# 24 of 49 tiles from stored blocks, built 9 steps apart; both planes in one 512-column product; bf16 lane numbers for the weighted picks; three row buffers, the last two stores by GpSimd

## What was changed

- Stored tiles: 24 instead of 22, so passes 1 to 4 have 25 sparse tiles and 150 steps instead of 27 and 162. Their blocks are built in pass 0, one tile in 9 steps instead of 10, with 12 instead of 8 one-hot buffers and a shorter sorting sequence. Pass 1 sorts 13 further tiles instead of 15, pass 3 sorts 12 as before. Pass 0 keeps 8 and pass 5 keeps 13 weighted tiles.
- In passes 2 to 4 one product of 512 columns takes both planes, into two halves of a PSUM bank; VectorE adds the halves. Pass 1 keeps two products.
- The picks of passes 0 and 5 compare with a bf16 iota instead of a float32 one. In the sorting, the product before the rank reduction is written in the order in which the reduction reads it.
- New rows rotate through three buffers instead of two. The last two tiles' planes of a pass are stored by GpSimd, ahead of its first gathers.

```diff
@@ -1366,28 +1367,35 @@
 RING = (SLOTS + MORE) // GC
 RS = D + 4
 CW = 3 * WT
-DENSE = [t for t in range(NT - 2) if t * 22 // (NT - 2) != (t + 1) * 22 // (NT - 2)]
+STORED = 24
+DENSE = [t for t in range(NT - 2) if t * STORED // (NT - 2) != (t + 1) * STORED // (NT - 2)]
 ND = len(DENSE)
 DENSE_PASSES = (1, 2, 3, 4)
-WEIGHTED = {0: DENSE[1:16:2], 5: sorted(DENSE[1::2] + DENSE[6:16:8])}
+WEIGHTED = {0: DENSE[1:16:2], 5: sorted(DENSE[1::2] + DENSE[6:7])}
 SPARSE = [[t for t in range(NT) if t not in (DENSE if k in DENSE_PASSES else WEIGHTED[k])] for k in range(PASSES)]
 GROUPS = [GT * len(SPARSE[k]) for k in range(PASSES)]
 GBASE = [sum(GROUPS[:k]) for k in range(PASSES + 1)]
 DSTEPS = GT * (len(SPARSE[1]) - 2)
-BINNED = [(0, t) for t in DENSE] + [(1 if j < 15 else 3, t) for j, t in enumerate(SPARSE[1])]
-BIN_AT = [10 * i for i in range(ND)] + [3 + 11 * (i % 15) for i in range(NT - ND)]
+APART = 9
+SORTED1 = 13
+SHORT = {0: 0, 1: 2, 2: 4, 3: 5, 4: 6, 5: 7, 6: 9, 8: 10, 9: 11}
+BINNED = [(0, t) for t in DENSE] + [(1 if j < SORTED1 else 3, t) for j, t in enumerate(SPARSE[1])]
+BIN_AT = [APART * i for i in range(ND)] + [3 + 11 * (i % SORTED1) for i in range(NT - ND)]
 BUILT = [(0, t) for t in DENSE] + [(5, t) for t in WEIGHTED[5]]
 PACE = GT * (NT - len(WEIGHTED[5])) // len(WEIGHTED[5]) - 1
-BUILD_AT = [10 * i for i in range(ND)] + [PACE * i for i in range(len(WEIGHTED[5]))]
+BUILD_AT = [APART * i for i in range(ND)] + [PACE * i for i in range(len(WEIGHTED[5]))]
 SUMMED = [(k, t) for k in (0, 5) for t in WEIGHTED[k]]
 NB = 13
-OXN = 8
+OXN = 12
 OWN = 3
 QN = 7
 QA = 4
 QB = [NT * n // QN for n in range(QN + 1)]
 HEAD = QB[QA]
-TAIL = 8
+HEAD_PACE = (4, 1, 1, 1, 1, 6, 7, 7)
+TAIL = len(HEAD_PACE)
+HEAD_AT = [x for x, n in enumerate(HEAD_PACE) for _ in range(n)]
+assert len(HEAD_AT) == HEAD
 AW = max(b - a for a, b in zip(QB, QB[1:])) * P // 4
 XB = sorted({b for a, e in zip(QB, QB[1:]) for b in (a, (a + e + 1) // 2)} | {NT})
 XN = len(XB) - 1
@@ -1396,17 +1404,19 @@
 RP = 2 * D
 HST = RP + 2
 PL = NT * HST
+HNB = 3
+LASTP = 2
 PLANE_AT = [0, D]
 RBG = -(-NT // 3)
 BIN = 64
 BC = 26
-STOREB = 24
+STOREB = 21
 MCR = 120
 PACK_AT = [1 + 25 * i // 8 for i in range(len(SPARSE[5]))]
-LASTB = {0: 28, 5: 7 + PACE}
+LASTB = {0: 26, 5: 7 + PACE}
 OFFSETS = [dict(Z=1, T=2, L=3, A=4, F=5, Q=6, F2=7, N=8, R=9, S=10)] + \
     [dict(O=-1, Z=1, T=2, H=3, L=4, F=5, Q=6, F2=7, R=8, S=9)] * 2 + \
-    [dict(O=-1, Z=1, T=2, H=3, L=4, X=4, F=5, Q=6, F2=7, Q2=8, F3=9, N=10, R=11, S=12)] + \
+    [dict(O=-1, Z=1, T=2, H=3, L=4, X=4, F=5, Q=6, F2=7, Q2=8, F3=9, N=9, R=10, S=11)] + \
     [dict(O=-1, Z=1, T=2, L=3, F=4, GT=5, G=6, LG=7), dict(Z=1, T=2, L=3, F=4, Q=5, F2=6, N=7)]
 STEPS = [GROUPS[k] + max(9, *OFFSETS[k].values()) for k in range(PASSES)]
 
@@ -1439,7 +1449,12 @@
             last = dense_step((i + 1) * NT - 1)
         else:
             last = BUILD_AT[BUILT.index((k, q))] + LASTB[k]
-        ends.append((last + (2 - last) % GT, q, "dense" if k in DENSE_PASSES else "weighted", i))
+        if k in DENSE_PASSES:
+            taken = {e for e, *_ in ends}
+            last = next(e for e in itertools.count(last) if e % GT in (1, 3) and e not in taken)
+        else:
+            last += (2 - last) % GT
+        ends.append((last, q, "dense" if k in DENSE_PASSES else "weighted", i))
     assert len({e for e, *_ in ends}) == NT
     return sorted(ends)
 
...
@@ -1623,8 +1638,9 @@
         s_dq = sem("dense_parts_done")
         s_rl = [sem(f"plane_rows{j}_loaded") for j in range(3)]
         s_low = sem("low_parts_made")
-        s_hn = [sem(f"new_rows{j}_stored") for j in range(2)]
-        s_pl = [sem(f"new_planes{j}_stored") for j in range(2)]
+        s_hn = [sem(f"new_rows{j}_stored") for j in range(HNB)]
+        s_pl = [sem(f"new_planes{j}_stored") for j in range(HNB)]
+        s_pp = [pool_sem(f"last_planes{j}_stored") for j in range(HNB)]
         s_hs = [sem(f"own_rows{j}_loaded") for j in range(2)]
         s_acc = [sem(f"second_outputs{j}_loaded") for j in range(len(ACC_PARTS) - 1)]
         s_pick = sem("pick_groups_built")
...
@@ -1764,7 +1780,9 @@
         SLOP, SHIP = bank(7, HCH, 288), bank(7, HCH, 320)
         BCNT = scratch(NT)
         BSUM = scratch(NT)
-        MVF = scratch(WT * BC * 5 // 2, bf16).rearrange("p (k f c) -> p k f c", f=5, c=BC)
+        MVFR = scratch(WT * BC * 5 // 2)
+        MVF = MVFR.bitcast(bf16).rearrange("p (k f c) -> p k f c", f=5, c=BC)
+        RANKS = MVFR[:, 0:WT * NT].rearrange("p (k s) -> p k s", k=WT)
         BINS = [scratch(4 * BC).rearrange("p (f c) -> p f c", f=4) for _ in range(2)]
 
         S0 = BB
...
@@ -1940,10 +1958,21 @@
 
         def rows_stored(j, m):
 
-            return 16 * sum(n // NT == 4 for n in range(j, m, 2))
-
-        def planes_stored(j, m):
-            return 16 * len(range(j, m, 2))
+            return 16 * sum(n // NT == 4 for n in range(j, m, HNB))
+
+        def by_pool(m):
+
+            return m % NT >= NT - LASTP
+
+        def wait_planes(e, m, at=range(HNB)):
+
+            for j in at:
+                late = sum(by_pool(n) for n in range(j, m, HNB))
+                early = len(range(j, m, HNB)) - late
+                if early:
+                    e.wait_ge(s_pl[j], 16 * early)
+                if late:
+                    e.wait_ge(s_pp[j], 16 * late)
 
         def nth(k, q):
             return k * NT + q
...
@@ -2023,11 +2052,11 @@
             return [pos for pos in range(NB) if pos * steps // NB == n]
 
         def one_hot_places(u, n):
-            return places(n - 11, 10) if BUILT[u][0] == 0 else places(n - 4, PACE)
+            return places(n - 9, APART) if BUILT[u][0] == 0 else places(n - 4, PACE)
 
         def weighted_places(u, n):
 
-            return places(n - 13) if BUILT[u][0] == 0 else places(n - 5, PACE)
+            return places(n - 11) if BUILT[u][0] == 0 else places(n - 5, PACE)
 
         def weighted_bank(u, pos):
             return 4 + (2 * ((NB * u + pos) % 2) if BUILT[u][0] == 5 else 0)
@@ -2050,7 +2079,8 @@
 
         def bin_step(k, g):
 
-            return [(b, g - BIN_AT[b]) for b, (of, _) in enumerate(BINNED) if of == k and 0 <= g - BIN_AT[b] <= 11]
+            return [(b, SHORT.get(g - BIN_AT[b], -1) if k == 0 else g - BIN_AT[b])
+                    for b, (of, _) in enumerate(BINNED) if of == k and 0 <= g - BIN_AT[b] <= 11]
 
         def compaction(c):
 
...
@@ -2171,8 +2200,10 @@
             def store_planes(k, p):
                 q = tile_at(k, p)
                 m = new_row(k, p)
+                if by_pool(m):
+                    return
                 sp.wait_ge(s_low, m + 1)
-                sp.dma_start(planes[k + 1][q * P:(q + 1) * P, :], new_row_at(m, RP)).then_inc(s_pl[m % 2], 16)
+                sp.dma_start(planes[k + 1][q * P:(q + 1) * P, :], new_row_at(m, RP)).then_inc(s_pl[m % HNB], 16)
 
             def load_own(k, p):
                 q = tile_at(k, p)
...
@@ -2367,12 +2396,16 @@
 
             for k in range(5):
                 if k:
-                    for j in range(2):
-                        pool.wait_ge(s_pl[j], planes_stored(j, k * NT))
+                    for p in range(NT - LASTP, NT):
+                        m = new_row(k - 1, p)
+                        q = tile_at(k - 1, p)
+                        pool.wait_ge(s_low, m + 1)
+                        pool.dma_start(planes[k][q * P:(q + 1) * P, :], new_row_at(m, RP)).then_inc(s_pp[m % HNB], 16)
+                    wait_planes(pool, k * NT)
                 for g in range(GROUPS[k]):
                     gather(k, g)
 
-            for j in range(2):
+            for j in range(HNB):
                 pool.wait_ge(s_hn[j], rows_stored(j, 5 * NT))
             pool.wait_ge(s_idx, 1)
             for c in range(MCR):
@@ -2432,7 +2465,9 @@
                     slot = n % RING * GC + i
                     c = g % GT * GC + i
                     pe.wait_ge(s_slot[slot], slot_count(k, n, slot))
-                    if k in DENSE_PASSES:
+                    if k in DENSE_PASSES and k > 1:
+                        last = mm(bank(j % 2, RP), slot_pick(k, slot), slot_row(k, slot, 0, RP), start=c == 0, stop=c == WT - 1)
+                    elif k == 1:
                         for m in range(2):
                             w = D + 2 if k == 1 and m == 1 else D
                             last = mm(bank(j % 2, w), slot_pick(k, slot), slot_row(k, slot, PLANE_AT[m], w),
@@ -2459,7 +2494,9 @@
                             pe.wait_ge(s_clean, 3)
                         pe.wait_ge(s_rl[r % 3], 16 * (r // 3 + 1))
                     at_block = e % XA * XW + (t - XB[x]) * P
-                    for m in range(2):
+                    if k > 1:
+                        last = mm(bank(5 + n % 2, RP), WIDE[:, at_block:at_block + P], plane(0, t, RP), start=t == 0, stop=t == NT - 1)
+                    for m in range(2 if k == 1 else 0):
                         w = D + 2 if k == 1 and m == 1 else D
```

(58 more changed lines are left out.)

## What the kernel has to compute

```python
edge_index = stack([src, dst])
x = layernorm(x + L0(x, src, dst, edge_weight))      # pass 0: segment_sum(w * x[src], dst)
x = layernorm(x + L1(x, edge_index))                 # passes 1 to 3: three GIN layers
#   agg = segment_sum(h[src], dst); z = (1 + eps) * h + agg
#   h = relu(layer_norm(relu(z @ W1 + b1) @ W2 + b2 + h))
x = layernorm(x + L2(x, src, dst))                   # pass 4: graph convolution, then top-2 of 64 experts, batch norm
x = layernorm(x + L3(x, src, dst, edge_weight))      # pass 5: segment_sum(w * x[src], dst)
```

## Where the time went without the edit

| | before |
|---|---|
| time, median of 3 (lowest to highest) | 5312.17 us (5311.19 to 5313.17) |
| profiled execution: time, span | 5315.3 us, 5313.7 us |
| granted TensorE clock, mean share of full speed | 0.937 |
| PE busy | 4566.2 us (86%) |
| DVE busy | 3810.3 us (72%) |
| POOL busy | 3536.6 us (67%) |
| ACT busy | 2240.4 us (42%) |

### Its profile

One profiled execution on the slowest core, in us unless ns is written; L12 is line 12 of the kernel. 1 busy time (PEld: TensorE's weight loads), 2 busy tenths in 40 slices (PEclk: granted clock), 3 DMA queues, 4 the chain that ended last, 5 costly groups with the idle time before them and its releaser, 6 DMA issues.

```text
span 5313.7 us, 92998 instructions
## 1 busy us (share of the span) xinstructions
PE 4566.2 (86%) x30541; PEld 4019.4 (76%) x30541; DVE 3810.3 (72%) x12429; ACT 2240.4 (42%) x5711; POOL 3536.6 (67%) x3561
## 2 busy tenths in 40 slices
PE   5999997698887898878888799985989967999997
PEld 3878774488886888868888688884888834888885
DVE  6888889288897998449998455558877746555553
ACT  3888886233332333324444233331323313444442
POOL 6776767577776777767777577772334363777776
PEclk8999998799998999989999799997999967999998
DMA  6443444688888888888888988884999943333333
GB/s 163 132 130 123 131 131 135 226 258 255 256 259 305 254 258 257 261 305 275 275 280 268 321 263 262 261 254 151 326 314 314 309 139 96 112 114 113 112 113 99
DMA packets 601951, 1143.49 MB, mean 215 GB/s; under 512 B 109338, under 2 KB 341528, under 8 KB 601180
## 3 DMA queue, kind: packets, MB, share of 16 engines
q0 software_dynamic: 232544, 720.10, 44.7%
q1 hardware_dynamic: 368922, 417.35, 23.7%
HBM read 1025.34 MB, written 113.05 MB: 214 GB/s over the span
## 4 chain that ended last, share of the span: by engine, by line
PE 23%; POOL 10%; DVE 9%; issue 7%; DMA 6%; SPq 0%; ACT 0%; DVEq 0%; POOLq 0%; ACTq 0%
POOL slot_rows L2365 6%; PE PS L2693 4%; PE PS L2702 4%; PE PS L2526 4%; PE PS L2441 3%; DMA slot_rows<-planes,REC 3%; POOL ring L2365 3%; PE PS L2486 2%; DVE slot_picks L3042 1%; PE PS L2464 1%; PE PS L2588 1%; PE PS L2712 1%; DMA ring<-expert_outputs,ring 1%; POOL ring L2390 1%; DMA ring<-table,REC 1%
## 5 line engine op out<-in xcount | busy, mean ns | idle before, releaser
L2365 POOL DMA_INDIRECT slot_rows<-planes,REC x1944 | 1879.8, 967 | 712.8 <-issue 614.0
L2464 PE MATMUL PS<-plane_rows,wide_blocks 128*128 128x256 f32 (+1 forms) x8624 | 1238.2, 296 | 18.1 <-DVE plane_rows L3424 12.1
L2464 PEld LDWEIGHTS PS<-plane_rows,wide_blocks 128*128 128x128 f32 x8624 | 1128.7, 197 | 29.1 <-DVE plane_rows L3424 12.3
L2907 ACT ACTIVATE wide_blocks<-HH 128x512 fp32r<-128x512 uint8 x1232 | 686.0, 574 | 774.9 <-PE PS L2464 713.4
L2438 PE MATMUL PS<-slot_rows,slot_picks 128*128 128x256 f32 (+1 forms) x3888 | 708.5, 303 | 279.7 <-DMA slot_rows<-planes,REC 273.9
L2438 PEld LDWEIGHTS PS<-slot_rows,slot_picks 128*128 128x128 f32 x3888 | 557.7, 196 | 371.6 <-DMA slot_rows<-planes,REC 320.1
L2365 POOL DMA_INDIRECT ring<-in_x,REC x555 | 539.3, 972 | 216.3 <-issue 153.5
L2441 PE MATMUL PS<-ring,pick 128*128 128x256 f32 x2082 | 581.9, 409 | 116.9 <-DMA ring<-in_x,REC 66.0
L2365 POOL DMA_INDIRECT ring<-table,REC x486 | 467.1, 961 | 225.8 <-issue 216.1
L2441 PEld LDWEIGHTS PS<-ring,pick 128*128 128x128 f32 x2082 | 394.9, 201 | 241.0 <-DMA ring<-in_x,REC 85.2
L3042 DVE TENSOR_SCALAR slot_picks<-iotab,REC 128x128 fp32r<-128x128 bf16 x1944 | 448.9, 304 | 82.2 <-PE PS L2438 76.0
(11 more groups left out here) (369 smaller groups left out, 7948.7 us busy)
## 6 DMA issues: line engine op xcount, KB each, us to landing
HH<-in_L_gnn_w SPq DMA_DIRECT2D x240, 512.0 KB, 6.0
HH<-dense_blocks SPq DMA_DIRECT2D x616, 112.0 KB
planes<-HN SPq DMA_DIRECT2D x196, 256.0 KB
plane_rows<-planes SPq DMA_DIRECT2D x64, 768.0 KB, 9.0
slot_rows<-planes,REC POOLq DMA_INDIRECT x1944
dense_blocks<-HH SPq DMA_DIRECT2D x22, 784.0 KB, 3.8
more<-in_L_gnn_b SPq DMA_DIRECT2D x120, 128.0 KB, 7.2
expert_outputs<-ring SPq DMA_DIRECT2D x120, 128.0 KB, 4.9
```

Source lines behind the costliest of these rows:

```text
L2365: pool.indirect_dma_start(to, None, planes[k] if dense else tables[k], bass.IndirectOffsetOnAxis(ap=at_rows, axis=0)).then_inc(s_slot[slot ...
L2464: last = mm(bank(5 + n % 2, w), WIDE[:, at_block:at_block + P], plane(m, t, w), start=t == 0 and m == 0, stop=t == NT - 1 and m == 1, skip ...
L2907: fn(WIDE[:, e % XA * XW:e % XA * XW + w], AB[n % QA][:, lo:lo + w], ACT.Copy).then_inc(s_ax, 1)
```

## Expected

GpSimd's gather issue was taken to bound the four passes with stored blocks, TensorE being 96% busy in pass 0. Sum: -181 + 20 + 20 + 12 - 10 = -139 us, so 5173 us, range 5125 to 5230 us.

## Measured

Change in run time: -1.3%.

| | before | after |
|---|---|---|
| time, median (lowest to highest) | 5311.68 us (5302.34 to 5320.03), 6 runs | 5240.51 us (5236.59 to 5248.58), 6 runs |
| ratio, 95% interval | | 0.9868 (0.9856 to 0.9881) |
| span of the profiled execution | 5313.7 us | 5235.5 us |
| PE, DVE, ACT, POOL busy | 4566.2, 3810.3, 2240.4, 3536.6 us | 4526.3, 3841.5, 2375.9, 3413.5 us |

The change gains 71 us, 1.3%: about half of the 139 us that were forecast. 5240 us lies above the range.

A forecast was written before the change was run, and what follows sets the result against it.

The forecast's parts named there:

- The gathers' pace and their number: Passes 1 to 4: GpSimd starts a gather per 1.26 us; 450 instead of 486 per pass save 45 us each, 181 in four.
- Pass 0, +12 us forecast: Pass 0: two more tiles, 27 bf16 matmuls of 181 ns each, about 10 us; with ScalarE at 86%, +12 us.
- Passes 2 and 3, -35 us forecast for each: Passes 2 and 3: of 45 us saved by fewer gathers, 10 us return in each as VectorE fills up.
- 10 us given back per pass: Two passes with edge sorting or histograms: VectorE, at 95%, adds halves, 49 x 0.42 us per pass; 10 us back each.
- needs half of the weight loads, so TensorE has room: Passes 2 to 4: one 512-column product halves the weight loads, so TensorE was not expected to hold these passes.
- Pass 1, -25 us forecast: Pass 1, keeping two products per block: 45 us saved by fewer gathers, 20 us of it given back.
- The 20 us given back for TensorE: Pass 1: TensorE gains 196 matmuls and loses 72, +18 us on some 540 busy, to fit in 567 us; 20 us back.
- Shorter ends of passes, -10 us forecast: Four ends of passes: shorter tails and a third row buffer save some 10 us.
- Lighter picks are no help: Pass 0 and the last pass: lighter picks were expected to save no time.

## Looking back

### Why the prediction was half right

- **The gathers' pace and their number: right.** The prediction said that GpSimd starts a gather every 1.26 us in passes 1 to 4, held by almost nothing but its own issue, and that 144 gathers fewer save 181 us. In pass 4, 36 fewer took 46 us off (611 to 564 us from the first gather to the last). With 22 stored tiles again, in the spacing and sorting of before, and all else of the change kept, the kernel took 5336 us: the two more tiles are worth 95 us in all.
- **Pass 0, +12 us forecast: it was +47, the largest error.** The step that failed priced the two more tiles by 27 bf16 matmuls each (the trace has 28), some 10 us of TensorE's time. That is not the cost. TensorE's busy time in the pass rose by only 5 us, but VectorE's rose by 37 and ScalarE's by 39, which the prediction did not price. And the builds stand 9 steps apart instead of 10, so 8 weighted tiles with 49 float32 products each, at 0.48 us, had to be made in 144 steps instead of 160, on an engine 94 to 96% busy. By the gathers' starts 15 steps of that stretch took 65 to 69 us where they had taken 61 to 63. So a build's 9 steps last about 40 us where its 10 steps had lasted 41.5, and the step saved is run behind that stretch at its full price of 3.85 us.
- **What the runs show of pass 0.** With 22 tiles in their old spacing it took 993 us, so the tiles and their spacing are the cause. With half of the weighted products left out of the changed kernel, and nothing else, it fell from 1041 to 995 us, so TensorE's time limits it. One step more in the sorting left it at 1039 us, so the shorter sorting is not the cause. Other starts of the builds (10 steps apart, then 8) moved it by 11 us only: the work of 24 tiles then stood in a later stretch, with VectorE 89 to 97% busy there and TensorE 68 to 80%. How the 47 us split between TensorE, VectorE and ScalarE stays open, for no run took work from the other two.
- **Passes 2 and 3, -35 us forecast for each: they were -29 and -5.** The prediction saw that VectorE was 95% busy in pass 3 and that an addition would come on top. The mechanism was right and its term was too small: 10 us given back per pass, where 16 and 40 of the 45 us were. VectorE's work in pass 3 is its tile chains and 12 sortings, and these do not shrink with the gathers: 36 fewer picks are 11 us less, 49 additions are 21 us more. With the addition left out pass 3 took 609 us and pass 2 571 us, instead of 620 and 589, and the whole kernel 5209.5 us instead of 5240.5. So the addition costs 31 us in all. The 609 us are still some 45 above the 564 us of pass 4. That this is VectorE's chains and sortings is argued: it is 92 to 95% busy in the sorting stretch without the addition, against 59 to 64% in pass 4, while TensorE is fuller in pass 4 (95 to 100%) than here (87 to 90%). No run isolated it.
- **A 512-column product "needs half of the weight loads, so TensorE has room": wrong.** One product of 512 columns keeps TensorE busy for 274 ns, two of 256 for 273 (pass 1 of the same run). The loads ran beside the products already: a load's record lasts 196 ns, and 256-column products start 120 ns apart. The Trainium skill, TensorE: Matmul & The Clock Gate, section "Step-by-step: what each phase is for", says that loads are pulled ahead of matmuls in flight when their row groups don't conflict or when they go to the background weight buffer; by that a load saved behind a wide product is worth nothing, and this case's 274 against 273 ns agrees. Going back to two products and no addition took 5209.8 us, a ratio of 0.9807 to before where the change has 0.9868: the fusion of the planes lost 0.6%.
- **Pass 1, -25 us forecast: it was -39.** The 20 us given back for TensorE were too many. It is 93 to 95% busy there now, and GpSimd still starts 78 gathers in 100 us, as before.
- **Shorter ends of passes, -10 us forecast: right.** The four gaps between the passes are 11 us shorter together.
- **"Lighter picks are no help": right, and they are not lighter.** A weighted pick with bf16 lane numbers takes 352 ns, with float32 ones it took 353. The Trainium skill, VectorE: DVE Perf Modes, section "What auto-detection actually checks", asks for all tensors of 16 bits for its packed one-port mode; the output stays float32 here, and the trace agrees in that nothing was gained. The ranks are hardly lighter either: in pass 3 the reduction fell from 1833 to 1066 ns, and the product that now writes in its order rose from 1079 to 1781 ns.

The main cause of the outcome: 144 gathers fewer are worth 181 us to GpSimd. Of this, 47 us went to pass 0, where two more tiles were built in a stretch that TensorE's time limits. Another 56 us went in passes 2 and 3, 31 us of it for an addition that bought nothing; the rest is put down to VectorE by its busy share.

### What to carry to other kernels

An engine that sets the pace gives back only as much as the next one allows: count the work that a change adds to every engine, stage by stage, against the new, shorter stage. The busy share alone does not tell how much room is left. In pass 4 TensorE was 95 to 100% busy and hardly held the gathers up, while in pass 3, with VectorE above 90%, 21 us of added work for it cost 11 us. Taking work from an engine, and seeing whether the stage gets shorter, tells it. Work that is packed into fewer steps of a full stretch does not get cheaper, and the steps that used to hide beside it are then paid elsewhere. Before two products are merged to save weight loads, see whether the loads are on the path at all, and price what the merged result costs the engine that reads it.

### What the runs showed of the hardware that was not expected

A 256-column product in fp32r keeps TensorE busy for 137 to 144 ns and a 512-column one for 274 ns, each with a load of 128 columns in front (196 ns by its record). That is nearly proportional to the columns, with no visible price for the load. The product of 128 x 882 values on VectorE takes 1079 ns in pass 3 when it writes in its own order and 1781 ns when it writes transposed (the last two dimensions swapped), while the reduction behind it falls from 1833 to 1066 ns: reading or writing the 882 values in the swapped order costs some 700 to 770 ns, on whichever side it stands here. The groups of VectorE in pass 3 (by line and form), first of before, then of after:

```profile
L3087 DVE TENSOR_REDUCE HH<-HH 128x18 f32<-128x882 f32 x12 | 22.0, 1833 | 0.1
...
L3085 DVE TENSOR_TENSOR HH<-HH 128x882 f32<-128x882 f32 x12 | 13.0, 1079 | 0.4
```

```profile
L3122 DVE TENSOR_TENSOR HH<-HH 128x882 f32<-128x882 f32 x12 | 21.4, 1781 | 0.4
...
L3124 DVE TENSOR_REDUCE HH<-HH 128x18 f32<-128x882 f32 x12 | 12.8, 1066 | 0.1
```
